# A selective scan in chunks on eight cores: the decay to the chunk's end moved from B to a second scaled copy of u

### What does this kernel compute?

```python
def _selective_scan(us, dts, As, Bs, Cs, Dsr, dtb):
    dt = jax.nn.softplus(dts + dtb)
    decay = jnp.exp(dt * As)
    xu = dt[..., None] * us
    Bh = jnp.repeat(Bs, R, axis=2)
    Ch = jnp.repeat(Cs, R, axis=2)
    def step(h, inp):
        dec, xu_t, b_t, c_t = inp
        h = dec[:, :, None, None] * h + xu_t[..., None] * b_t[:, :, None, :]
        y = jnp.einsum('bkdn,bkn->bkd', h, c_t)
        return (h, y)
    ...
    return ys + us * Dsr

xs = _cross_scan(xi)                       # rows, columns, and both reversed
x_dbl = jnp.einsum('blkd,kcd->blkc', xs, x_proj_weight)
ys = _selective_scan(us, dts, As, Bs, Cs, Dsr, dtb)
y = _cross_merge(...)                      # then a layer norm and w_out
```

### What does the change do?

`scale_u` now writes two copies of u at once, one scaled by dt and one by wsuf·dt; `inner` reads the first and `add_state` the second. B goes unweighted from PSUM into `bpad`, where runs of zeros lie between the chunks, and `add_state` picks [B, 0] or [0, B] by its start. GpSimd's `weigh_b` is gone. ScalarE's copy of the tokens becomes two copies, and `decf` has half its length, with the forward scan in two parts.

```diff
-        dt = sb("dt", NC * R)
+        dtw = sb("dtw", 2 * NC * R)
+        dt, wsuf = dtw[:, 0:NC * R], dtw[:, NC * R:2 * NC * R]
...
-        tokp = take(NC * ND, QUIET)
+        tokp = take(NC * NCT, QUIET)
+        ud = take(4 * HALF * 2 * Q).rearrange("p (s g k t) -> p s g k t", s=4, g=HALF, k=2)
...
-        up = take(4 * R * DH).rearrange("p (s n) -> p s n", s=4)
+        up = take(4 * 2 * R * DH, ring_at0).rearrange("p (s k n) -> p s k n", s=4, k=2)
...
-        decf = take(NST)
+        decf = take(NST // 2)
...
+        bpad = take(2 * N * NC + N, ARENA - BRING * HALF * C - 2 * N * NC - N)
+        bpad3 = bpad[:, 0:2 * N * NC].rearrange("p (c n) -> p c n", n=2 * N)
...
-                             dec[0:C, 0:SLOT].unsqueeze(1).broadcast_to((C, DH, SLOT))).then_inc(decf_laid, 16)
+                             dec[0:C, 0:SLOT].unsqueeze(1).broadcast_to((C, DH // 2, SLOT))).then_inc(decf_laid, 16)
...
                         pe.wait_ge(up_ready, n0 + (c + 1))
-                        pe.wait_ge(bh_ready, n0 + (c + 1))
...
-                                               bcw[part, (c - 1 + k) % BRING, g, 32 * r:32 * r + 32],
-                                               up[part, (c - 1 + k) % 4, h * DH:(h + 1) * DH], start=(g == 0), stop=(g == HALF - 1))
+                                               bpad[part, 2 * N * (c - 1 + k) + N * (1 - g):2 * N * (c - 1 + k) + N * (1 - g) + 2 * N],
+                                               up[part, (c - 1 + k) % 4, 1, h * DH:(h + 1) * DH], start=(g == 0), stop=(g == HALF - 1))
...
-                            i = mm(y_bank(q)[32 * r:32 * r + 32, g, k, :], up[:, c % 4, h * DH:(h + 1) * DH],
+                            i = mm(y_bank(q)[32 * r:32 * r + 32, g, k, :], up[:, c % 4, 0, h * DH:(h + 1) * DH],
...
-                                i = ac(tok3[Q * d:Q * d + Q, TB * t + e:TB * t + TB - 1 + e:2, :],
-                                       bank[2 + n % 2][Q * e:Q * e + Q, 0:TB * ND].rearrange("p (c n) -> p c n", c=TB // 2)
-                                       [:, :, ND * d:ND * d + ND], ACT.Copy)
+                                rows, part = slice(Q * d, Q * d + Q), slice(TB * t + e, TB * t + TB - 1 + e, 2)
+                                src = bank[2 + n % 2][Q * e:Q * e + Q, 0:TB * ND].rearrange("p (c n) -> p c n", c=TB // 2)
+                                ac(bpad3[rows, part, N:2 * N], src[:, :, ND * d:ND * d + N], ACT.Copy)
+                                i = ac(tok3[rows, part, :], src[:, :, ND * d + N:ND * d + ND], ACT.Copy)
...
+                    nc.gpsimd.memset(bpad, 0.0)
...
-                    def weigh_b(c):
-                        if c == 0:
-                            pool.wait_ge(wsuf_ready, img * 2 + (o + 1))
-                        if c >= BRING:
-                            pool.wait_ge(dh_ready, n0 // 2 + (c - BRING) // 2 + 1)
-                        weigh(wsuf, 0)(c).then_inc(bh_ready, 1)
-
-                    skewed([(0, weigh_b), (-1, weigh_g_share)])
+                    skewed([(0, weigh_g_share)])
...
-                        v.tensor_tensor(up[:, c % 4].rearrange("p (r d) -> p r d", r=R),
-                                        bank[c % 2][:, 0:R * DH].rearrange("p (r d) -> p r d", r=R),
-                                        rc(dt)[:, one(c), :].rearrange("p c r -> p (c r)").unsqueeze(2).broadcast_to((128, R, DH)),
+                        if c == 0:
+                            dve.wait_ge(wsuf_ready, img * 2 + (o + 1))
+                            own(v.tensor_tensor(wsuf, wsuf, dt, ALU.mult))
+                        shape = (128, 2, R, DH)
+                        v.tensor_tensor(up[:, c % 4].rearrange("p k (r d) -> p k r d", r=R),
+                                        bank[c % 2][:, 0:R * DH].rearrange("p (r d) -> p r d", r=R).unsqueeze(1).broadcast_to(shape),
+                                        dtw[:, :].rearrange("p (k c r) -> p c k r", k=2, r=R)[:, c].unsqueeze(3).broadcast_to(shape),
                                         ALU.mult).then_inc(up_ready, 1)
...
-                    v.tensor_tensor_scan(fwd, decf[0:C], fwd, 0.0, ALU.mult, ALU.add).then_inc(fwd_scanned, 1)
+                    for k in range(2):
+                        part = fwd[:, k * (NST // 2):(k + 1) * (NST // 2)]
+                        i = v.tensor_tensor_scan(part, decf[0:C], part, 0.0, ALU.mult, ALU.add)
+                    i.then_inc(fwd_scanned, 1)
```

More of the change, by code:

```diff
@@ L41 @@
 ND = R + 2 * N
+NCT = R + N
 SLOT = NC + 1
@@ L146, in build @@
         rstds = sb("rstds", 4 * NBLK)[:, :].rearrange("p (i n) -> p i n", i=4)
-        wsuf = sb("wsuf", NC * R)
         ecum = sb("ecum", NC * R)
@@ L152, in build @@
         xT = sb("xT", L)
-        ARENA = 40649
+        ARENA = 40952
         arena = sb("arena", ARENA)
@@ L200, in build @@
         ring_at0 = at[0]
-        ud = take(4 * HALF * 2 * Q, ring_at0).rearrange("p (s g k t) -> p s g k t", s=4, g=HALF, k=2)
-        up = take(4 * R * DH).rearrange("p (s n) -> p s n", s=4)
+        up = take(4 * 2 * R * DH, ring_at0).rearrange("p (s k n) -> p s k n", s=4, k=2)
         ring_at = at[0]
@@ L215, in build @@
         bcw_flat = take(BRING * HALF * C, ARENA - BRING * HALF * C)
+        bpad = take(2 * N * NC + N, ARENA - BRING * HALF * C - 2 * N * NC - N)
+        bpad3 = bpad[:, 0:2 * N * NC].rearrange("p (c n) -> p c n", n=2 * N)
         bcw = bcw_flat.rearrange("p (s g n) -> p s g n", s=BRING, g=HALF)
         dtraw, expn, onep, den, aclip = (take(NC * R, ring_at + k * NC * R) for k in range(5))
-        side = take(SIDERING * SIDETAPS * QUART, ring_at0).rearrange("p (s k n) -> p s k n", s=SIDERING, k=SIDETAPS)
+        side = take(SIDERING * SIDETAPS * QUART, gm_at + NBLK * C).rearrange("p (s k n) -> p s k n", s=SIDERING, k=SIDETAPS)
         ot = take(NBLK * C, gm_at)
@@ L246, in rc @@
         def rc(t):
-            return t[:, :].rearrange("p (c r) -> p c r", c=NC)
+            return t[:, 0:NC * R].rearrange("p (c r) -> p c r", c=NC)
         def state(d):
@@ L316, in build @@
         ut_ready, up_ready = sem("ut_ready"), sem("up_ready")
-        bh_ready, dh_ready, dh_read = sem("bh_ready"), sem("dh_ready"), sem("dh_read")
+        dh_ready, dh_read = sem("dh_ready"), sem("dh_read")
         r_ready, d_ready, e_ready, m_dve, m_pool = (sem(n) for n in ("r_ready", "d_ready", "e_ready", "m_dve", "m_pool"))
@@ L1081, in _ @@
                     act.wait_ge(onep_ready, img * 2 + (o + 1))
-                    ac(dt[:, :], onep[:, :], ACT.Ln).then_inc(ln_ready, 1)
+                    ac(dt, onep[:, :], ACT.Ln).then_inc(ln_ready, 1)
                     act.wait_ge(cum_ready, (img * 2 + o) * 2 + 1)
-                    ac(wsuf[:, :], bank[7][:, 0:NC * R], ACT.Exp).then_inc(wsuf_ready, 1)
+                    ac(wsuf, bank[7][:, 0:NC * R], ACT.Exp).then_inc(wsuf_ready, 1)
                     def keep_sums(c):
@@ L1263, in weigh_c @@
                             pool.wait_ge(c_ready, n0 // 2 + (c - BRING) // 2 + 1)
-                        weigh(ecum, N)(c).then_inc(ct_ready, 1)
+                        weigh(ecum, 0)(c).then_inc(ct_ready, 1)
                     skewed([(0, weigh_c)])
@@ L1459, in _ @@
                     ph.end()
-                    own(v.tensor_tensor(rc(dtraw), tok3[:, :, 2 * N:2 * N + R], dtb[:, o, :].unsqueeze(1).broadcast_to((128, NC, R)), ALU.add))
+                    own(v.tensor_tensor(rc(dtraw), tok3[:, :, N:N + R], dtb[:, o, :].unsqueeze(1).broadcast_to((128, NC, R)), ALU.add))
                     v.scalar_tensor_tensor(expn[:, :], dtraw[:, :], -1.0, dtraw[:, :], ALU.mult, ALU.max).then_inc(abs_ready, 1)
@@ L1470, in _ @@
                     dve.wait_ge(ln_ready, img * 2 + (o + 1))
-                    own(v.tensor_tensor(dt[:, :], dt[:, :], den[:, :], ALU.subtract))
-                    own(v.scalar_tensor_tensor(dt[:, :], dtraw[:, :], 0.0, dt[:, :], ALU.max, ALU.add))
+                    own(v.tensor_tensor(dt, dt, den[:, :], ALU.subtract))
+                    own(v.scalar_tensor_tensor(dt, dtraw[:, :], 0.0, dt, ALU.max, ALU.add))
                     v.tensor_tensor(rc(aa), rc(dt), aneg[:, o, :].unsqueeze(1).broadcast_to((128, NC, R)),
```

### What did one profiled run look like?

How to read it: one execution, slowest core, us unless ns; L and a number is a source line. 1 busy time by engine, 2 the same in 40 slices (tenths; PEclk the granted TensorE clock), 3 DMA queues, 4 the chain that set the end, 5 groups by cost and what they waited for, 6 DMA issues and landing times.

```text
span 1545.2 us, 45849 instructions; the slowest of 8 cores (1529.1 to 1545.2 us)
## 1 busy us (share of the span) xinstructions
PE 1353.0 (88%) x19928; PEld 937.5 (61%) x19928; DVE 905.5 (59%) x1312; ACT 700.6 (45%) x1546; POOL 530.4 (34%) x705
## 2 busy tenths in 40 slices
PE   5899999288989998879989999983899899888897
PEld 5887863055555855456888787532555467554477
DVE  2412248968971339994452223499599512599754
ACT  2344307345663436664334441354466434366451
POOL 6000004625744206664220000065077341265641
PEclk9999959689999999999989997796999999999999
DMA  4000000001000001010010000000010000100001
GB/s 78 1 1 1 1 0 0 0 2 23 4 4 2 3 1 24 4 33 13 15 28 2 1 1 1 0 0 1 1 24 4 3 2 2 22 4 4 2 3 42
DMA packets 25733, 13.84 MB, mean 9 GB/s; under 512 B 24704, under 2 KB 25280, under 8 KB 25408
## 3 DMA queue, kind: packets, MB, share of 16 engines
q1 hardware_dynamic: 24336, 10.62, 3.4%
q10 hardware_dynamic: 1200, 0.30, 0.2%
HBM read 4.57 MB, written 3.15 MB: 5 GB/s over the span
## 4 chain that ended last, share of the span: by engine, by line
PE 70%; DVE 21%; issue 6%; ACT 2%; DMA 1%; DVEq 1%; ACTq 0%; SPq 0%; PEldq 0%
PE bank L889 9%; DVE arena L1407 8%; PE bank L655 6%; PE bank L643 6%; PE bank L726 5%; PE bank L872 5%; PE bank L834 4%; PE bank L799 4%; DVE r L1487 4%; PE bank L738 3%; PE bank L524 3%; PE bank L820 3%; PE bank L623 3%; PE bank L668 3%; PE bank L772 2%
## 5 line engine op out<-in xcount | busy, mean ns | idle before, releaser
L1487 DVE TENSOR_TENSOR r<-a,tri 128x768 f16<-128x768 f16 x256 | 229.2, 897 | 4.3 <-PE bank L799 4.2
L383 POOL TENSOR_TENSOR arena<-arena 128x384 f32<-128x384 f32 x128 | 149.4, 1167 | 132.9 <-ACT arena L1110 125.1
L1229 POOL TENSOR_TENSOR arena<-wsuf,arena 128x96 f32<-128x96 f32 x256 | 124.8, 507 | 181.4 <-ACT wsuf L1084 181.4
L1110 ACT ACTIVATE arena<-bank 128x384 f32<-128x384 f32 x256 | 126.0, 492 | 133.3 <-PE bank L799 132.9
L1532 DVE TENSOR_TENSOR arena<-arena,bank 96x512 f32<-96x512 f32 x64 | 63.8, 996 | 182.7 <-PE bank L889 182.7
L1407 DVE SCALAR_TENSOR_TENSOR arena<-arena,wconv 96x1024 f32<-96x1024 f32 x72 | 147.5, 2058 | 18.7 <-ACT arena L1020 16.7
L799 PE MATMUL bank<-r,after 128*128 128x384 f16 x512 | 125.9, 328 | 34.9 <-DVE r L1487 33.7
L726 PE MATMUL bank<-arena,wbc 128*128 128x512 f32 x128 | 97.3, 895 | 57.4 <-DVE arena L1417 55.9
L889 PE MATMUL bank<-arena 32*32 32x128 f32 x3072 | 139.6, 274 | 1.6 <-ACT arena L1154 1.6
L1229 POOL TENSOR_TENSOR arena<-ecum,arena 128x96 f32<-128x96 f32 x256 | 99.9, 414 | 116.9 <-PE bank L872 111.8
L1044 ACT ACTIVATE arena<-arena 96x256 f32<-96x256 f32 x256 | 136.2, 533 | 2.6 <-DVEq L344 2.6
(11 more groups left out here) (171 smaller groups left out, 2379.3 us busy)
## 6 DMA issues: line engine op xcount, KB each, us to landing
arena<-dec SPq DMA_DIRECT2D x4, 780.0 KB, 6.9
arena<-in_x SPq DMA_DIRECT2D x2, 1536.0 KB, 13.1
out<-arena SPq DMA_DIRECT2D x8, 384.0 KB, 2.9
cst<-in_consts SPq DMA_DIRECT2D x1, 483.0 KB, 6.4
wbc<-in_wbc SPq DMA_DIRECT2D x1, 192.0 KB, 5.6
arena<-in_W2T ACTq DMA_DIRECT2D x1, 144.0 KB, 8.3
arena<-in_W ACTq DMA_DIRECT2D x1, 144.0 KB, 13.9
w1t<-in_W1T SPq DMA_DIRECT2D x1, 144.0 KB, 14.2
```

The costliest lines, as they stand in the source:

```text
L383: return eng.tensor_tensor(mk[:, c % WRING].rearrange("p (r t) -> p r t", r=R), ee[:, c % WRING].rearrange("p (r t) -> p r t", r=R), gm3[: ...
L1229: return tt(own_rows(c), rc(weight)[:, c, :].rearrange("p (g r) -> p g r", g=HALF).unsqueeze(3).broadcast_to((128, HALF, RH, N)), tok3[:, ...
L1487: v.tensor_tensor(r16[:, c % 2].rearrange("p k (t r) -> p k t r", r=R), a16[:, :, R * c:R * c + R].unsqueeze(2).broadcast_to((128, 2, Q, R ...
```

### How fast was the old version?

| | us |
|---|---|
| time, median of 3 runs (1547.3 to 1553.72) | 1552.86 |
| profiled execution, its own time | 1547.08 |
| profiled execution, span of the slowest core (core 5) | 1545.2 |
| spans of all cores | 1529.1 to 1545.2 |
| PE busy (88% of the span) | 1353.0 |
| DVE busy (59%) | 905.5 |
| ACT busy (45%) | 700.6 |
| POOL busy (34%) | 530.4 |

### Faster or slower?

Slower: a run takes 0.72% more time than it did.

The changed kernel takes 1559.62 us (median of 11 runs, 1558.34 to 1577.5) against 1552.86 us before (median of 11, 1545.98 to 1557.4). The ratio is 1.0072, with a 95% interval of 1.0048 to 1.0096: slower by 7 to 15 us, some 11 us. The ratio is taken over fast executions alone (in a slow one the cores of a die show a lower clock and take longer), but among those of the changed kernel it counts two, 1573.67 and 1577.5 us, in which two or three cores already stood at a clock of 0.915 to 0.921; the two medians differ by only 6.8 us.

What follows compares the result with a forecast made beforehand. The prediction took VectorE to set the pace in the four chunk loops. From 1553 us it added 51 (PSUM product) and 3 (small additions), and subtracted 19 (short products), 4 (idle time) and 10 (alignment): 1574 us, range 1545 to 1592.

Steps and rivals of the forecast that it cites:

- The product out of PSUM grows from 0.34 to 0.54 us: VectorE's product out of PSUM in the four loops, doubled from 192 to 384 elements: 0.20 us times 256, 51 us added.
- removing its short products is worth 19 us through VectorE: Four loops: without GpSimd's 256 wsuf products VectorE's f16 product is stretched less, some 13 us plus 6 us gained.
- GpSimd's long products stay, and so do VectorE's waits for them: Four loops: VectorE's f16 product still takes 1.15 to 1.38 us beside GpSimd's long products, against 0.54 us with GpSimd idle.
- the forecast's way to a faster kernel: PSUM product covers GpSimd's long ones, f16 mean falls from 0.90 to near 0.60 us, 77 against 51; near 1530 us; faster 0.17.
- A new alignment of VectorE and GpSimd gains 10 us: Loops: VectorE and GpSimd fall into a new alignment after the change, perhaps 10 us gained.
- VectorE sets the pace of all four loops, and only the first o=0 loop has idle time, which absorbs 4 us: Four chunk loops: VectorE is the limit; only the first o=0 loop leaves it idle time, absorbing about 4 us.
- 3 us for the small additions: Split scan, product of wsuf and dt, and a longer memset together add an estimated 3 us.

### Why was the prediction right, and where a step missed?

The main cause of the slowdown: the second scaled copy of u makes a product of VectorE, which sets the pace of the o=1 loops, longer (346 to 544 ns, 256 times), and the removal of GpSimd's short products gives back less than that. In the four chunk loops the addition alone, with the short products still there, cost 28.2 us (415.1 to 443.3), and the removal then gave back 14.5 (to 428.8). Forecast were 1574 us and a slower kernel with 0.67; measured were 1559.62 us, a ratio of 1.0072 [1.0048, 1.0096]. Direction and range held. The forecast growth was 21 us, the measured one 13.7 in the loops and 11 (7 to 15) in the whole kernel.

- *The product out of PSUM grows from 0.34 to 0.54 us, 51 us.* It held: 346 to 544 ns, 50.6 us.
- *GpSimd itself is not the limit, and removing its short products is worth 19 us through VectorE.* The kind held, the size was less: with 64 such products a loop put back into the changed kernel it took 1.0161 of the time of before instead of 1.0072, 14 us, and VectorE was busy 13.8 us more.
- *GpSimd's long products stay, and so do VectorE's waits for them.* It held only in sum. On the slowest core the f16 product fell from 897 to 602 ns (75.4 us), as the forecast's way to a faster kernel had it (0.60), but the f32 product, which that way left out, rose from 605 to 1041 ns (55.9 us). A VectorE product with two SBUF inputs and a GpSimd product take turns; the longer product out of PSUM, which takes no part in this, shifted the order so that the f32 product was the one to start second. With the copy of 192 elements put back into the changed kernel the f32 product was at 574 ns and the f16 one at 747; with GpSimd's share of the C·B products taken away both were at 541 to 544 ns. That the two shifts sum to -19.5 us, near the 19 forecast for the short products alone, is chance: the kernel before has f16 means of 808 to 940 ns on its eight cores, and the sum changes with the core.
- *A new alignment of VectorE and GpSimd gains 10 us.* It had no row behind it. With the short products put back into the changed kernel, VectorE was busy for 3 to 6 us less than the longer PSUM product alone would give; that is what the shifted waits gained.
- *VectorE sets the pace of all four loops, and only the first o=0 loop has idle time, which absorbs 4 us.* This is the step that failed. In the slowest core's loops VectorE was busy 30.4 us longer and they grew by 13.9 us; 16.5 us went into idle time that VectorE had in all four: 9.1 in the first, 3.5 in the third, 1.7 and 2.3 in the o=1 loops (over the medians of the cores 33.6 us longer, 13.7 of growth, some 20 absorbed). The second o=0 loop counted as full, at 88.0 of 94.0 us, though these numbers leave 6 us. In the kernel before, the o=0 loops took 96.2 to 99.3 us on every core with VectorE busy for anything from 79.8 to 93.0 us: its busy time there did not decide their length. Only the o=1 loops were VectorE's, and they carry 10.3 of the 13.9 us.
- *3 us for the small additions.* Of these only the product of wsuf and dt is in the loops, four times. No run shows 3 us: outside the loops no difference shows that the cores share.

By medians of the cores, in the loops: 50.6 for the PSUM product, -3 from the shifted waits, -14 from the removal, -20 absorbed by idle time, which comes to the measured 13.7. The forecast had 51, -10, -19, -4 and +3 for the small additions. So its nearness to the result is in part luck: 16 us too little for the idle time and the 3 us for small additions stood against 12 us too much gain from the alignment and the removal. The way from 13.7 to 11 lies inside the interval and is not settled.

Taken in the other order the parts are alike: undoing the addition in the changed kernel gives 24.3 us in the loops (428.8 to 404.5), and the removal with the short PSUM product gives 10.6 (415.1 to 404.5).

Not settled in full is what holds the o=0 loops at 95 to 98 us when VectorE has time to spare. With GpSimd's share moved to VectorE in the kernel before they took 97.4 and 98.1 us, as long as before, with VectorE waiting 33.5 us for TensorE, and in the first of them TensorE waited only 1.4 us for VectorE's products. That speaks for TensorE as the limit; no run changed its work.

### What carries over to other kernels?

Where VectorE sets the pace, count a GpSimd product as VectorE time if both read two operands from SBUF. Here one of GpSimd's 0.99 us products cost VectorE a wait of about 0.6 us (79 us over 128 of them: the f16 product at 602 against 544 ns, the f32 one at 1041 against 541), more than the 0.54 us that VectorE needs to do the work itself, and taking all of GpSimd's C·B products away made the changed kernel 1.2% faster (ratios 0.9954 and 1.0072). When the length of one operation changes, look at every operation of its engine that can collide, not only at the one that collides now: a wait that leaves one product may come back on the next. And before putting a cost on an engine in full, take its idle time from windows over the exact loop, on several cores: where its busy time differs from core to core and the loop's length does not, that engine does not set the pace.

### What did the runs show of the hardware?

- An operand in PSUM keeps a VectorE product clear of GpSimd. The 192-element one took 0.34 to 0.36 us in 60 of 60 cases, 42 of them begun inside a GpSimd product; the f16 and f32 products with two SBUF inputs took up to 1.38 us in place of 0.54.
- The wait goes both ways: GpSimd's long product took 1.43 us in place of 0.99 where its record and that of the f16 product begin within 0.03 us. In the mean it fell from 1167 to 1032 ns with the change.
- In one order of issue the same pair cost 0.71 us at each meeting (1.25 against 0.54 us, every second chunk of an o=0 loop); the GpSimd products at 448.63 and 451.67 us lie 3.04 us apart, each released by ScalarE, which waits for TensorE, which waits for VectorE's f16 product, so the collision comes back in the same place.
- A profiled VectorE duration contains its wait for GpSimd: the same kernel on eight cores shows 373.4 to 396.8 us of busy time in loops whose lengths sum to 413.5 to 417.6 us.
